# Second experts on rows sorted by expert without padding, in 39 masked (tile, expert) pairs, with a new step order in the second attention

**Profiler page.** The page is one execution under the profiler, slowest core; times in us unless marked ns, Lnnn a source line. Parts: engine busy times, 40 slices in busy tenths (PEclk is TensorE's granted clock), DMA queues, the critical chain, the costliest instruction groups (busy, mean ns, idle before and its releaser), DMA issues.

```text
span 424.5 us, 9252 instructions
## 1 busy us (share of the span) xinstructions
PE 330.3 (78%) x3034; PEld 278.5 (66%) x3035; DVE 264.7 (62%) x698; ACT 198.5 (47%) x538; POOL 204.6 (48%) x215
## 2 busy tenths in 40 slices
PE   1878999965799999638989999861599988888800
PEld 1546888753699999616666777640399877778700
DVE  2488999967355555247877777648656555554425
ACT  3565777646132333226777777844133322333213
POOL 1254787751667775421122222101367777777710
PEclk9996999986599999957999999985579999999955
DMA  6793000010111111087000000000011111111144
GB/s 194 303 371 92 8 25 21 20 32 1 43 32 51 45 48 39 32 274 222 2 15 14 15 16 14 15 26 1 12 46 54 49 53 49 52 53 49 52 146 172
DMA packets 19351, 29.27 MB, mean 69 GB/s; under 512 B 4350, under 2 KB 11314, under 8 KB 19186
## 3 DMA queue, kind: packets, MB, share of 16 engines
q1 hardware_dynamic: 14625, 19.60, 14.1%
q0 software_dynamic: 3968, 8.13, 6.0%
q10 hardware_dynamic: 720, 1.05, 0.7%
HBM read 21.56 MB, written 7.21 MB: 68 GB/s over the span
## 4 chain that ended last, share of the span: by engine, by line
PE 55%; POOL 13%; ACT 8%; DVE 8%; issue 8%; DMA 6%; SPq 0%; DVEq 0%; ACTq 0%; POOLq 0%
PE ps L1142 13%; POOL y_scratch L1092 7%; PE ps L1152 6%; POOL xg L1085 6%; PE ps L633 5%; PE ps L654 4%; PE ps L847 3%; PE ps L817 3%; PE ps L852 2%; PE ps L837 2%; PE ps L602 2%; DMA shared<-y_scratch 2%; PE ps L1065 2%; ACT probs_t L775 2%; PE ps L333 1%
## 5 line engine op out<-in xcount | busy, mean ns | idle before, releaser
L1142 PE MATMUL ps<-xg_t,score_mat 128*128 128x128 f32 x680 | 92.6, 287 | 0.5 <-ACT xg_t L1167 0.3
L1142 PEld LDWEIGHTS ps<-xg_t,score_mat 128*128 128x128 f32 x680 | 85.5, 201 | 2.0 <-issue 1.1
L1092 POOL DMA_INDIRECT y_scratch<-y_out,ids_put x62 | 64.1, 1034 | 29.8 <-DVE y_out L1221 16.5
L1085 POOL DMA_INDIRECT xg<-xn_scratch,ids_get x62 | 60.9, 982 | 30.2 <-issue 16.8
L1152 PE MATMUL ps<-w_down,work 128*128 x496 | 65.2, 275 | 0.1
L1152 PEld LDWEIGHTS ps<-w_down,work 128*128 128x128 f32 x496 | 60.2, 192 | 0.3 <-issue 0.3
L1167 ACT COPY xg_t<-ps 128x128 f32<-128x128 f32 x62 | 16.5, 266 | 78.6 <-PE ps L1132 78.6
L1198 DVE COPY score_mat<-shared 128x512 f32 (+1 forms) x62 | 33.4, 541 | 18.1 <-issue 9.4
L1213 DVE TENSOR_TENSOR work<-ps,b_up 128x512 f32<-128x512 f32 x39 | 26.9, 689 | 24.7 <-PE ps L1142 24.6
L802 POOL TENSOR_SCALAR xn<-base,mv,rs 128x128 f32<-128x128 f32 x16 | 12.9, 809 | 59.4 <-ACT rs L792 59.4
L1132 PE MATMUL ps<-k_sb,xg 128*128 128x128 f32 x62 | 19.6, 316 | 18.1 <-DMA xg<-xn_scratch,ids_get 17.2
(11 more groups left out here) (193 smaller groups left out, 641.4 us busy)
## 6 DMA issues: line engine op xcount, KB each, us to landing
shared<-in_w SPq DMA_DIRECT2D x1, 4096.0 KB, 18.3
xn_scratch<-xo SPq DMA_DIRECT2D x32, 64.0 KB, 1.7
shared<-in_w SPq DMA_DIRECT2D x1, 2048.0 KB, 10.3
base<-y_scratch SPq DMA_DIRECT2D x6, 256.0 KB, 3.8
res<-in_x SPq DMA_DIRECT2D x1, 1024.0 KB, 7.3
xg<-xn_scratch,ids_get POOLq DMA_INDIRECT x62, 2.5
y_scratch<-y_out,ids_put POOLq DMA_INDIRECT x62, 2.3
wkv_sb<-in_wkv SPq DMA_DIRECT2D x1, 512.0 KB, 3.9
```

What stands on the lines that cost most here:

```text
L1085: pool.indirect_dma_start(xg[:, t % RING, :], None, xn_dram, bass.IndirectOffsetOnAxis(ap=ids_get[:, t:t + 1].bitcast(U32), axis=0)).then_ ...
L1092: pool.indirect_dma_start(y_dram, bass.IndirectOffsetOnAxis(ap=ids_put[:, j:j + 1].bitcast(U32), axis=0), y_out[:, j % RING, :], None).the ...
L1142: last = nc.tensor.matmul(bank[:, c % 4 * P:(c % 4 + 1) * P], w_slot[:, q, c * P:(c + 1) * P], xg_t[:, q, :], start=True, stop=True)
```

**Old kernel.**

- median of 3 runs: 423.38 us (423.2 to 425.68)
- the profiled execution's own time: 426.32 us
- span of its profile: 424.5 us
- PE busy: 330.3 us (78%)
- DVE busy: 264.7 us (62%)
- POOL busy: 204.6 us (48%)
- ACT busy: 198.5 us (47%)

**Reference program.**

```python
def reference(x, ctx_1024, mask_B_ik0, ...):
    ...
    def _L1_xattn_ref(queries, keys, values, valid_lens, Wq, Wk, Wv, Wo):
        ...
        q = jnp.einsum('bsd,hde->bhse', queries, Wq)
        ...
        scores = jnp.einsum('bhqe,bhke->bhqk', q, k) / math.sqrt(HD)
        ...
        attn = jax.nn.softmax(scores, axis=-1)
        out = jnp.einsum('bhqk,bhke->bhqe', attn, v)
        out = out.transpose(0, 2, 1, 3).reshape(queries.shape[0], queries.shape[1], H * HD)
        return out @ Wo
    ...
    def _L1_ffn_ref(x, W1, b1, W2, b2, Wr, br):
        D = 128
        H = 512
        E = 8
        TOPK = 2
        B, S, _ = x.shape
        xf = x.reshape(-1, D)
        logits = xf @ Wr + br
        topv, _ = lax.top_k(logits, TOPK)
        thresh = topv[:, TOPK - 1:TOPK]
        masked = jnp.where(logits >= thresh, logits, -jnp.inf)
        weights = jax.nn.softmax(masked, axis=-1)
        h = jax.nn.gelu(jnp.einsum('td,edh->eth', xf, W1) + b1[:, None, :], approximate=False)
        expert_out = jnp.einsum('eth,ehd->etd', h, W2) + b2[:, None, :]
        out = jnp.einsum('etd,te->td', expert_out, weights)
        return out.reshape(B, S, D)
    x = x + jnp.tanh(g_xattn[0]) * _L0_xattn_ref(_layernorm(x, axis=-1), ctx_1024, ...)
    x = x + jnp.tanh(g_ffn[0]) * _L0_ffn_ref(_layernorm(x, axis=-1), L0_ffn_router_w, L0_ffn_router_b, L0_ffn_w1, L0_ffn_w2)
    x = x + jnp.tanh(g_xattn[1]) * _L1_xattn_ref(_layernorm(x, axis=-1), ctx_1024, ctx_1024, mask_B_ik0, L1_xattn_Wq, L1_xattn_Wk, L1_xattn_Wv, L1_xattn_Wo)
    x = x + jnp.tanh(g_ffn[1]) * _L1_ffn_ref(_layernorm(x, axis=-1), L1_ffn_W1, L1_ffn_b1, L1_ffn_W2, L1_ffn_b2, L1_ffn_Wr, L1_ffn_br)
    return x
```

**Patch.** The sorted list of the second experts has no padding any more: 4096 (row, choice) places fill exactly 32 tiles. A tile may hold rows of several experts, so the experts run over 39 pairs of (tile, expert): every tile and, for each of the seven borders, one pair more. There are 32 gathers, 32 turns and 32 scatters, and still 39 products with up and down weights. All 32 turned tiles are kept in SBUF, over space of the attention, and each pair's result is added to its tile in SBUF through a mask of the rows that belong to the expert, in two DVE operations (bias and product). The copy of a pair's up weights goes from DVE to ACT. POOL issues scatter j after gather j + 15, and waits for pair j + 7. PE and DVE read the tile's number beside the expert's from tables. A memset on POOL clears the results at the start of the second attention. The routing has no count of blocks, and a table of pairs and masks is made on DVE before the row numbers. In the second attention DVE subtracts the maxima before it forms o_t, ACT computes the reciprocal deviations ahead of the sums, PE turns xn and xo first in a step, the output projection follows the scores, and the router's products go to a bank of their own, to which the bias is added once at the end.

```diff
-MAXSLOTS = 2 * NT + E - 1
+SORTED = 2 * NT
+N_PAIRS = SORTED + E - 1
+MAXSLOTS = N_PAIRS
...
         vw_t = temp[:, 8 * CTX:8 * CTX + B * H0 * NKEY].rearrange("p (b c) -> p b c", b=B)
-        key_blk = sb("key_blk", [P, B, GK])
-        vt_blk = sb("vt_blk", [P, B, GK])
-        value_blk = sb("value_blk", [P, B, len(GCHUNKS), D])
-        q_t = sb("q_t", [P, 2, P])
+
+        blocks = sb("blocks", [P, 2 * B * GK + B * len(GCHUNKS) * D + 2 * P])
+        key_blk = blocks[:, 0:B * GK].rearrange("p (b c) -> p b c", b=B)
+        vt_blk = blocks[:, B * GK:2 * B * GK].rearrange("p (b c) -> p b c", b=B)
+        value_blk = blocks[:, 2 * B * GK:2 * B * GK + B * len(GCHUNKS) * D].rearrange("p (b c d) -> p b c d", b=B, d=D)
+        q_t = blocks[:, 2 * B * GK + B * len(GCHUNKS) * D:].rearrange("p (k n) -> p k n", k=2)
+        sorted_xt = blocks[:, 0:SORTED * P].rearrange("p (t n) -> p t n", t=SORTED)
         o_t = sb("o_t", [P, P])
...
+        sorted_y = shared[:, E * FFN:E * FFN + SORTED * D].rearrange("p (t d) -> p t d", t=SORTED)
...
@@ dve_second_attention @@
                     norm_b_2(dve, nc.vector.tensor_scalar, i)
-                i, = tiles(t, LOGITS_2)
-                if i is not None:
-                    dve.wait_ge(s.logit, seen + i + 1)
-                    nc.vector.tensor_tensor(logits[:, i, :], logit_2_ps, rb[:, 1, :], ALU.add).then_inc(s.logit_out, 1)
...
                                                    res[:, i_rows, :], ALU.mult, ALU.add).then_inc(s.base, 1)
-                if i_out is not None:
-                    dve.wait_ge(s.pv, seen + i_out + 1)
...
+                    nc.vector.tensor_tensor(res[:, i_out, :], out_ps, base[:, i_out, :], ALU.add).then_inc(s.res, 1)
                 if i_rows is not None:
                     dve.wait_ge(s.st_a, seen + i_rows + 1)
...
                                             ALU.max).then_inc(s.max, 1)
-                i_values, = tiles(t, VALUES_2)
-                if i_values is not None:
-                    dve.wait_ge(s.rec, seen + i_values + 1)
-                    nc.vector.tensor_tensor(o_t[:, :], o_ps, sums_r[:, 1, :], ALU.mult).then_inc(s.o_t, 1)
-                if i is not None:
                     dve.wait_ge(s.max, seen + i + 1)
                     if i >= 1:
                         dve.wait_ge(s.exp, seen + i)
                     nc.vector.tensor_tensor(by_head(sub), scores_ps,
                                             spread(mx[:, :].rearrange("p (g h) -> p g h", g=GROUPS),
                                                    [P, GROUPS, GH, NKEY], 3), ALU.subtract).then_inc(s.sub, 1)
+                i_values, = tiles(t, VALUES_2)
+                if i_values is not None:
+                    dve.wait_ge(s.rec, seen + i_values + 1)
+                    nc.vector.tensor_tensor(o_t[:, :], o_ps, sums_r[:, 1, :], ALU.mult).then_inc(s.o_t, 1)
 
         def act_second_attention(act):
             s, L = att, LAYERS[1]
...
@@ act_second_attention @@
                     if i_router >= 2:
                         act.wait_ge(s.logit, seen + i_router - 1)
                     nc.scalar.copy(xo_t[:, i_router % 2, :], xo_ps).then_inc(s.xo_t, 1)
+                i_a, i_b = tiles(t, RSTD_A_2, RSTD_B_2)
+                slot = (t - 1) % 4
+                if i_a is not None or i_b is not None:
+                    if i_a is not None:
+                        act.wait_ge(s.mv_a, seen + i_a + 1)
+                    if i_b is not None:
+                        act.wait_ge(s.mv_b, seen + i_b + 1)
+
+                    both = slice(slot if i_a is not None else 4 + slot, 5 + slot if i_b is not None else 1 + slot, 4)
+                    nc.scalar.activation(rs[:, both, 0:1], mv[:, both, 1:2], ACT.Ln, bias=kc("eps")).then_inc(s.ln_a, 1)
+                    act.wait_ge(s.ln_a, seen + t)
+                    nc.scalar.activation(rs[:, both, 1:2], rs[:, both, 0:1], ACT.Exp, scale=-0.5).then_inc(s.rs_a, 1)
                 i, = tiles(t, VALUES_2)
                 if i is not None:
...
                         nc.scalar.copy(q_t[:, i_query % 2, :], q_ps).then_inc(s.q_t, 1)
-                i_a, i_b = tiles(t, RSTD_A_2, RSTD_B_2)
-                slot = (t - 1) % 4
-                if i_a is not None or i_b is not None:
...
...
@@ pool_second_attention @@
         def pool_second_attention(pool):
             s = att
+            pool.wait_ge(ffn[0].weights, LAYERS[0].slots)
+            nc.gpsimd.memset(sorted_y[:, :, :], 0.0).then_inc(init.zero, 1)
             for t in STEPS_2:
                 i, = tiles(t, NORM_A_2)
...
@@ pe_second_attention @@
             for t in STEPS_2:
-                i, = tiles(t, OUT_2)
-                if i is not None:
-                    pe.wait_ge(s.o_t, i + 1)
+                i, i_router = tiles(t, QUERY_2, ROUTER_2)
+                if (i is not None or i_router is not None) and t > QUERY_2:
                     pe.wait_ge(s.q_t, min(t - QUERY_2, NT))
-                    nc.tensor.matmul(out_ps, o_t[:, :], wqkvo1_sb[:, 3, :], start=True, stop=True).then_inc(s.pv, 1)
+                if i is not None:
+                    pe.wait_ge(s.xn, seen + i + 1)
+                    nc.tensor.transpose(xn_ps, xn[:, i % 2, :], ident).then_inc(s.xn_turned, 1)
+                if i_router is not None:
+                    pe.wait_ge(s.xo, seen + i_router + 1)
+                    if i_router >= 1:
+                        pe.wait_ge(s.xo_t, seen + i_router)
+                    nc.tensor.transpose(xo_ps, xo[:, i_router % RING, :], ident).then_inc(s.xo_turned, 1)
                 i, = tiles(t, SCORES_2)
                 if i is not None:
                     pe.wait_ge(s.q_t, i + 1)
...
                     last.then_inc(s.scores, 1)
-                i, = tiles(t, VALUES_2)
+                i, i_turned = tiles(t, OUT_2, VALUES_2)
+                if i is not None:
+                    pe.wait_ge(s.o_t, i + 1)
+                    if i_turned is not None:
+                        pe.wait_ge(s.probs_t, seen_twice + i_turned * NC + 2)
+                    nc.tensor.matmul(out_ps, o_t[:, :], wqkvo1_sb[:, 3, :], start=True, stop=True).then_inc(s.pv, 1)
+                i, i_logits = tiles(t, VALUES_2, LOGITS_2)
+                if i_logits is not None:
+                    pe.wait_ge(s.xo_t, seen + i_logits + 1)
+                    pe.wait_ge(s.o_t, min(t - VALUES_2, NT))
+                    nc.tensor.matmul(logits_2_ps[:, i_logits, :], xo_t[:, i_logits % 2, :], rw[:, 1, :], start=True,
+                                     stop=True).then_inc(s.logit, 1)
                 if i is not None:
                     pe.wait_ge(s.probs_t, seen_twice + (i + 1) * NC)
                     if i >= 1:
...
-                i_out, = tiles(t, OUT_2)
-                if i is not None or i_router is not None:
-                    if i_out is not None:
-                        pe.wait_ge(s.res, seen + i_out + 1)
-                    elif t > QUERY_2:
-                        pe.wait_ge(s.q_t, min(t - QUERY_2, NT))
-                if i is not None:
-                    pe.wait_ge(s.xn, seen + i + 1)
-                    nc.tensor.transpose(xn_ps, xn[:, i % 2, :], ident).then_inc(s.xn_turned, 1)
-                if i_router is not None:
-                    pe.wait_ge(s.xo, seen + i_router + 1)
-                    if i_router >= 1:
-                        pe.wait_ge(s.xo_t, seen + i_router)
-                    nc.tensor.transpose(xo_ps, xo[:, i_router % RING, :], ident).then_inc(s.xo_turned, 1)
-                i_turn, i_logits = tiles(t, SOFTMAX_2, LOGITS_2)
+                i_turn, i_out = tiles(t, SOFTMAX_2, OUT_2)
                 if i_turn is not None:
                     pe.wait_ge(s.exp, seen + i_turn + 1)
                     if i_turn >= 1:
                         pe.wait_ge(s.probs_t, seen_twice + i_turn * NC)
                     turn_probs(i_turn, 0)
-                    if i_logits is not None:
-                        pe.wait_ge(s.logit_out, seen + i_logits + 1)
+                    if i_out is not None:
+                        pe.wait_ge(s.res, seen + i_out + 1)
                     turn_probs(i_turn, 1)
                 if i is not None:
                     pe.wait_ge(s.xn_t, seen + i + 1)
...
-                if i_router is not None:
-                    pe.wait_ge(s.xo_t, seen + i_router + 1)
-                    if i_router >= 1:
-                        pe.wait_ge(s.logit_out, seen + i_router)
-                    if i_turn is not None:
-                        pe.wait_ge(s.probs_t, seen_twice + i_turn * NC + 2)
-                    nc.tensor.matmul(logit_2_ps, xo_t[:, i_router % 2, :], rw[:, 1, :], start=True,
-                                     stop=True).then_inc(s.logit, 1)
...
@@ dve_route: the block after the positions @@
+        def dve_pairs(dve, layer, link):
+            r, NS = rout[layer.n], layer.slots
+            edges = E - 1
+
+            def at_edges(ap, n, axis):
```

(205 more changed lines are left out.)

100 lines of the change are left out of this document (62 added, 38 removed).

**Outcome.** Faster: a run takes 3.9% less time than it did.

The changed kernel takes 408.06 us (median of 4 runs, 406.01 to 408.88) against 424.53 us before: a ratio of 0.9605, 95% interval 0.9551 to 0.9658, or 14.5 to 19.1 us less. Its profiled execution took 407.93 us by its own time, with a span of 406.1 us. The forecast was 411 us, 403 to 420.

A forecast was written before the change was run, and what follows sets the result against it. The prediction took POOL's stream of 78 indirect DMAs to bound the second experts and DVE's late subtraction to delay the second attention's steps; 423.4 - 8.5 - 4 gave about 411 us, 8 times in 10 between 403 and 420.

The forecast's parts named there:

- Not all of 14 DMAs comes off the end: Second experts: of 18 us fewer POOL issues, 8 to 10 us saved; PE holds the first gathers and the last pairs.
- The middle part: Second experts, near 329 to 373 us: 17 gathers and scatters at 2.57 us each, paced by POOL.
- What was called cheap: Second experts: ACT's added weight copy stays below PE's pace; DVE's mask and pair table and the dropped block count about cancel.
- the forecast's 1.5 us: Second experts: ACT's work per pair with turning copy, weight copy (0.58 us) and gelu, below PE's pace.
- the way to a slower kernel: Second experts: number reads and waits hold 39 pairs at 2.75 us or more, about 429 us; slower by over 1%: 0.08.
- The limit that it named: Second attention: with the subtraction first, PE and ACT, each with near 5 us of work per step, become the limit.
- DVE set the step: Second attention: DVE's o_t waits 1.34 us for the sums, delaying subtraction and next scores; subtraction first shortens this loop about 1.6 us.
- 8.5 and 4 us: The forecast's two savings: 8.5 us in the second experts, 4 us in the second attention, taken off 423.4 us.

**Why the prediction was right.**

**The main cause** of the 16.5 us, with about 9 of them, is that POOL issues 64 indirect DMAs in the second experts instead of 78. They were the limit of that stage: one gather and one scatter came every 2.57 us, almost all of it issuing, and beyond its usual gaps of 0.3 us POOL waited for only 1.2 us, so that no other arrangement of 78 could have ended much earlier. The stage, from the first gather to the last scatter, shrank from 100.4 to 90.7 us. With 14 gathers put back that feed nothing, while tiles, pairs and copies stayed as changed, it took 108.0 us and the whole kernel 426.75 us, more than before the change. The new sorting and pairs alone, with the old attention, gave 414.24 us against 423.89.

**Not all of 14 DMAs comes off the end**, as forecast. At 1.28 us each they are 18 us; 9.7 came. In the changed kernel POOL stands idle for 29.3 us inside the stage, of which 63 gaps of 0.3 us are its usual pace, so 10.4 us are real waits; before it was 24.3 us with 77 such gaps, 1.2 us of waits. These waits, 9 us more than before, give back about 8 of the 18 us (a single DMA also became 0.01 us shorter), and they lie at two ends: the gathers that run ahead of the first scatter are held by PE's turns, and the last scatters wait for the pairs that follow the last tile. The forecast had placed these events from rows of before; counted from the first gather, the part in which gathers and scatters alternate was to begin at 24.8 us (measured 24.7) and end at 69 us (68.3), and the last scatter to land at 93 us (92.9). The same waits are why 78 DMAs take 108 us in the new arrangement and took 100 in the old one.

**The middle part came out on time partly by luck.** The forecast let POOL alone set the pace there, at 2.57 us for a gather and a scatter, with PE faster at 1.9 us. POOL did issue there without a pause beyond 0.3 us, from 322.66 to 373.89 us. But PE was no longer faster by much: from the 5th to the 26th tile it took 2.09 us per tile (308.41 to 352.30 us), partly because PE paused where the program reads the numbers of the next four pairs, for 0.34 to 0.78 us at four of six such places. That the reading is what takes the time is not shown. PE waited at most 1.4 us for gathers behind the first few, and the followed chain runs over PE up to 353 us. The two streams ended level, so fewer DMAs still would gain little unless PE's pairs became shorter too; that is read from this one trace and was not run.

**What was called cheap was cheap.** ACT's turn copy, weight copy and gelu took 0.27, 0.62 and 0.63 us per pair, the forecast's 1.5 us, under PE's pace. The table of pairs and masks on DVE and the dropped count of blocks cancelled: the routing took 18.29 us before and 18.27 us after. That a pair's numbers and waits would hold each pair at 2.75 us, the way to a slower kernel, did not happen (the forecast named no row for this price): behind the first few pairs PE took 1.95 to 2.24 us per pair, as the mean of each four, and 1.78 us for the pairs behind the last tile.

**The relief of DVE is not the reason**, as far as the kernel before can tell. The copy of the up weights on ACT alone, in the kernel before, measured 423.22 us against 423.89 (ratio 0.995 to 1.0012), with POOL's period unchanged. The Trainium skill's "Perfetto Trace Analysis", section "Optimizing Scalar/DVE Operations", says that moving work from DVE to ScalarE may make sense where DVE is saturated; this trace agrees from the other side: DVE was busy for 53 us of the 100 between 306 and 406 us before.

**The attention was mis-sized, and its way was only half right.** The forecast gave it 4 us, 0.25 us for each of 16 steps. The stretch shrank by 5.55 us, from 105.3 to 99.75, and the new order alone measured 419.24 us against 423.89. The twelve steps from the 4th tile's maxima to the 16th's lost 3.5 us (64.74 to 61.20), close to the forecast; what it had not counted are the tiles' last stages behind the 16th's maxima, 3.1 us shorter (17.59 to 14.50), against 1.1 us more ahead of the 4th's. The limit that it named, PE and ACT with near 5 us of work per step each, was PE alone: PE is busy for 32.6 of 33 us now, ACT for 27.4, and before the change ACT was busy for 4.1 us of a step (24.96 of 33 us).

The forecast held that DVE set the step: its subtraction stood behind o_t, which waited 1.34 us for the sums, and the next scores waited for the subtraction. In the chain of waits before, the step of 5.47 us is another loop, in which DVE has no part: PE turned xn and xo late in the step, ACT copied them, formed the sums and only then copied the probabilities, and PE waited 0.42 us for these copies. The loop over o_t lay just below, by a run of the changed kernel. With o_t put back ahead of the subtraction, and all else as changed, the chain of waits runs over the sums, o_t, the subtraction and the next scores, at 5.33 us a step against 5.12 us, and the kernel took 411.34 us. So both orders were needed for the shorter step. Of the 3.5 us in the twelve steps, 2.3 came with DVE's order on top of the rest (63.47 to 61.20), and 1.3 with the order on PE and ACT and the router's products together, as did the 3.1 us behind the last maxima. For the whole stretch that is 2 us (101.73 to 99.75) and 3.6 us. Which part of the second group does how much was not tried, nor was DVE's order alone in the kernel before.

**The sum.** The forecast took off 8.5 and 4 us, 12.5 in all; the two parts run alone took off 8.7 and 4.7 us, 13.4 in all, and the whole change 16.5 us. The 3 us that are left are about the noise of these three times together (3.1 us) and have no cause that a run shows. The end of the kernel, 2.4 us shorter in the one trace than in the other, is no part of the change: with the padded experts and the new attention, whose code behind the last scatter is that of before, it took 16.8 us, against 19.9 us in the profile before and 17.5 us after.

**What to carry to other kernels.**

Where the chain of waits is one engine's issuing at an even period, count its operations: here fewer of them shortened the stage, and relief of DVE did not. Then ask what paces the stage at its start and end, since a saving of issues is given back wherever the engine has to wait for others, here about 8 of 18 us, and how far below it the next engine lies. Idle time ahead of an instruction does not tell whether it is in the loop that sets the step: o_t waited 1.34 us where it was not in the chain, and 0 us where it was. Follow the chain of waits for a whole step, and undo one order at a time.

**What was not expected of the hardware.**

In the second experts an indirect DMA of 128 rows costs POOL the same in all of these kernels, on average 0.96 to 1.0 us and a gap of 0.3 us, whether it gathers or scatters, and whether it fills a buffer that is used or one that nothing reads; in the kernel after, the data land 2.25 to 2.77 us after the issue starts. The Trainium skill's "Perfetto Trace Analysis", section "DMA Instruction — SWDGE (GPSIMD)", says that the profile's end of such an instruction is the end of making its descriptors, not of moving the data. This trace agrees: the gather issued at 363.86 us had its data 2.77 us later, while its record is 1.06 us long.

The stretch behind the last scatter, mostly loads and stores of DRAM, took 16.4 us (copy on ACT), 16.8 us (new attention) and 19.9 us (kernel before) with the same code: a difference of 3.5 us there, between two single traces, says nothing about a change.
